# Casting half of the w2 weights on GpSimd, in the queue that loads them

## The chip, the cores and the metric

One Trainium2 chip (trn2), all 8 cores. Every core runs the same program on one batch element of x, and the cores don't exchange data. The metric is the device time of the slowest core, in microseconds.

## What is computed

One layer over x of shape (8, 2048, 2048), in float32:

```python
xn = _layernorm(x, axis=-1)
# attention part: q, k = relu(xn@Wq)/S, relu(xn@Wk)/S; v = xn@Wv; u = silu(xn@Wu)
#   kv = k^T v per head; out = srms_norm(q kv) * u; s = out @ Wo
# feed-forward part, 16 blocks of 512 hidden columns, the top 4 of them per token:
h = jnp.einsum('nf,ibf->nib', xf, W1b)
h = jax.nn.gelu(h, approximate=False) * mask[:, :, None]
y = jnp.einsum('nib,fib->nf', h, W2b)
x = x + s * _silu(y)
```

There are 16 heads of 128. W1 is 8192 x 2048 and W2 is 2048 x 8192. The kernel computes all 16 blocks and multiplies by the mask.

## The kernel before

The instruction order of each engine is written out by hand: `p.e(engine, ...)` appends an instruction to that engine's queue, `p.w(engine, sem, value)` a wait for a semaphore, `p.dma(engine, ..., sem)` a transfer issued from that engine's queue, and `p.wd(engine, token)` a wait until that transfer has landed. Each queue is processed in order. cT, cV, cS and cG count the instructions of TensorE (PE), VectorE (DVE), ScalarE (ACT) and GpSimd (POOL). `p.e` also makes an engine wait for its own last counted instruction.

The stages follow each other: layer norm, transposes and routing; k, v and k^T v (first cast at 615.9 us of the span); the feed-forward part (first matmul at 1313.2); q, u and attention by head (first q matmul at 4495.1); and the output projection (first matmul at 6189.4). The change is in the feed-forward part.

That part runs over two halves of the tokens (`Hh`, 1024 each) and, in each, over eight slabs of 1024 hidden columns. A slab goes like this:

- The mask rows are read (L395, SyncE's queue), spread over the partitions by TensorE (L397) and copied by ScalarE (mbc, L401).
- For each of 8 groups `jc` of 128 hidden columns, two halves of w1 are loaded from SyncE's queue (L410) and cast to bf16 by ScalarE (w1b, L413); TensorE forms hps (L422), ScalarE applies GELU (hm, L426), VectorE multiplies by the mask (L430).
- Then two output column halves `fh`. For each, 16 chunks of w2t (128x512 float32, 256 KB) are loaded into w2ring (L441) and cast to bf16 into w2b[fh] (L445, ScalarE). The loads of fh=0 are issued from SyncE's queue, those of fh=1 from GpSimd's. w2ring has two buffers, one for each `cc`, and both halves share them: a load waits until the previous cast from its buffer is done (`w2cast_slot`).
- When all 16 casts of a half are done, TensorE multiplies: 8 token tiles, 16 matmuls each (yps, L455). VectorE copies (L462) or adds (L464) yps to y_acc.

w2b has a buffer for each half, so fh=1 can be loaded and cast while TensorE multiplies fh=0. At the end of each `Hh` ScalarE applies SiLU to y_acc (L470) and GpSimd issues the stores of it (L473).

The lines of the loading loop, for both halves:

```python
p.w(qeng, cS, w2cast_slot[cc])
dd = p.dma(qeng, lambda e, ...: e.dma_start(out=w2ring[cc][:], in_=w2t_d[...]), qsem)
p.wd("scalar", dd)
if jc == 0 and cc == 0:
    p.w("scalar", cT, w2cons_fh[fh])
p.e("scalar", lambda e, ...: e.copy(out=w2b[fh][:, ...], in_=w2ring[cc][:]), inc=cS)
w2cast_slot[cc] = p.v(cS)
```

Of the kernel before, what the change touches and what calls it, by code (L numbers as in the profile page):

```python
# [92 lines left out]
def build(nc):  # L93
    es = ExitStack()
    p = Prog(nc, es)
# [21 lines left out]
    cT = p.sem("cT")  # L117
    cV = p.sem("cV")
    cS = p.sem("cS")
    cG = p.sem("cG")  # L120
# [172 lines left out]
    for ncx in range(4):  # L293
        par = ncx % 2
        for i in range(NC):
            rs = (ncx * NC + i) % 4
            p.w("sync", cS, wring_cast[rs])
            dd = p.dma("sync", lambda e, i=i, ncx=ncx, rs=rs: e.dma_start(out=wring[rs][:], in_=wk_d[i * 128:(i + 1) * 128, ncx * 512:(ncx + 1) * 512]), dS)
# [5 lines left out]
        for i in range(NC):  # L304
            rs = (ncx * NC + i) % 4
            p.w("sync", cS, wring_cast[rs])
            dd = p.dma("sync", lambda e, i=i, ncx=ncx, rs=rs: e.dma_start(out=wring[rs][:], in_=wv_d[i * 128:(i + 1) * 128, ncx * 512:(ncx + 1) * 512]), dS)
# [51 lines left out]
    w2b = [p3.enter_context(nc.sbuf_tensor(f"w2b{i}", [128, 8 * 1024], BF16)) for i in range(2)]  # L359
    w1ring = [p3.enter_context(nc.sbuf_tensor(f"w1ring{i}", [128, 1024], F32)) for i in range(2)]  # L360
    w1b = [p3.enter_context(nc.sbuf_tensor(f"w1b{i}", [128, 1024], BF16)) for i in range(2)]
    w2ring = [p3.enter_context(nc.sbuf_tensor(f"w2ring{i}", [128, 512], F32)) for i in range(2)]
# [9 lines left out]
    hmmask_done = {}  # L372
    gst_dma = [None, None]
    w2cast_slot = [0, 0]
    w2cons_fh = [0, 0]
    yadd_slot = [0, 0]
    mrow_guard = [0, 0]
# [3 lines left out]
    for Hh in range(2):  # L381
        tok0 = Hh * 1024
        for slab in range(8):
            b0 = slab * 2
            if (Hh, slab) != (0, 0):
                p.w("tensor", cS, gelu_done[(Hh, slab - 1, 7) if slab > 0 else (Hh - 1, 7, 7)])
            p.w("tensor", cS, mask_done[NT - 1])
            for bb in range(2):
                b = b0 + bb
                if bb == 1:  # L390
                    p.w("tensor", cS, p.v(cS))
                for gg in range(2):
                    p.w("sync", cS, mask_done[NT - 1])
                    p.w("sync", cT, mrow_guard[0])
                    mrow_dma = p.dma("sync", lambda e, b=b, gg=gg, tok0=tok0: e.dma_start(out=mrow[0:1, :], in_=maskT[b:b + 1, tok0 + gg * 512: tok0 + (gg + 1) * 512]), dS)  # L395
                    p.wd("tensor", mrow_dma)
                    p.e("tensor", lambda e, gg=gg: e.matmul(hps[0][:, gg * 512:(gg + 1) * 512], onesrb[0:1, :], mrow[0:1, :], start=True, stop=True), inc=cT)  # L397
                    mrow_guard[0] = p.v(cT)
                bcmm = p.v(cT)
                p.w("scalar", cT, bcmm)  # L400
                p.e("scalar", lambda e, bb=bb: e.copy(out=mbc[bb][:], in_=hps[0][:, 0:1024]), inc=cS)  # L401
            mbc_done = p.v(cS)
            p.w("tensor", cS, mbc_done)

            for jc in range(8):
                jg = slab * 8 + jc
                sl = jc % 2
                for hf in range(2):
                    p.w("sync", cS, w1cast[hf])
                    w1dma[hf] = p.dma("sync", lambda e, jg=jg, hf=hf: e.dma_start(out=w1ring[hf][:], in_=w1r_d[jg, :, hf * 1024:(hf + 1) * 1024]), dS)  # L410
                    p.wd("scalar", w1dma[hf])
                    p.w("scalar", cT, w1cons[hf])
                    p.e("scalar", lambda e, hf=hf: e.copy(out=w1b[hf][:], in_=w1ring[hf][:]), inc=cS)  # L413
                    w1cast[hf] = p.v(cS)
                if (Hh * 64 + jg) >= 1:
                    p.w("tensor", cS, gelu_done.get((Hh, slab, jc - 2), gelu_done.get((Hh, slab - 1, jc + 6), 0)))
                for hf in range(2):
                    p.w("tensor", cS, w1cast[hf])
                    for ng in range(2):
                        for ii in range(8):  # L420
                            i = hf * 8 + ii
                            p.e("tensor", lambda e, i=i, ii=ii, ng=ng, sl=sl, hf=hf, tok0=tok0: e.matmul(hps[sl][:, ng * 512:(ng + 1) * 512], w1b[hf][:, ii * 128:(ii + 1) * 128], A[:, i * L + tok0 + ng * 512: i * L + tok0 + (ng + 1) * 512], start=(i == 0), stop=(i == NC - 1)), inc=(cT if (i == NC - 1 and ng == 1) or (ii == 7 and ng == 1) else None))  # L422
                    w1cons[hf] = p.v(cT)
                hmm = p.v(cT)
                p.w("scalar", cT, hmm)
                p.e("scalar", lambda e, jc=jc, sl=sl: e.activation(out=hm[:, jc * 1024:(jc + 1) * 1024], in_=hps[sl][:], func=AF.Gelu), inc=cS)  # L426
                gelu_done[(Hh, slab, jc)] = p.v(cS)
                p.w("vector", cS, gelu_done[(Hh, slab, jc)])
                p.w("vector", cS, mbc_done)
                p.e("vector", lambda e, jc=jc, bb=jc // 4: e.tensor_tensor(out=hm[:, jc * 1024:(jc + 1) * 1024], in0=hm[:, jc * 1024:(jc + 1) * 1024], in1=mbc[bb][:], op=OP.mult), inc=cV)  # L430
                hmmask_done[(Hh, slab, jc)] = p.v(cV)
            hm_ready = p.v(cV)

            for fh in range(2):
                qeng = "sync" if fh == 0 else "gpsimd"
                qsem = dS if fh == 0 else dG
                for jc in range(8):
                    jg = slab * 8 + jc
                    for cc in range(2):
                        p.w(qeng, cS, w2cast_slot[cc])  # L440
                        dd = p.dma(qeng, lambda e, jg=jg, fh=fh, cc=cc: e.dma_start(out=w2ring[cc][:], in_=w2t_d[jg * 128:(jg + 1) * 128, fh * 1024 + cc * 512: fh * 1024 + (cc + 1) * 512]), qsem)  # L441
                        p.wd("scalar", dd)
                        if jc == 0 and cc == 0:
                            p.w("scalar", cT, w2cons_fh[fh])
                        p.e("scalar", lambda e, jc=jc, fh=fh, cc=cc: e.copy(out=w2b[fh][:, jc * 1024 + cc * 512: jc * 1024 + (cc + 1) * 512], in_=w2ring[cc][:]), inc=cS)  # L445
                        w2cast_slot[cc] = p.v(cS)
                w2_ready = p.v(cS)
                p.w("tensor", cV, hm_ready)
                p.w("tensor", cS, w2_ready)
                for t8 in range(8):  # L450
                    sl = t8 % 2
                    p.w("tensor", cV, yadd_slot[sl])
                    for jc in range(8):
                        for fg in range(2):
                            p.e("tensor", lambda e, t8=t8, jc=jc, fg=fg, fh=fh, sl=sl: e.matmul(yps[sl][:, fg * 512:(fg + 1) * 512], hm[:, jc * 1024 + t8 * 128: jc * 1024 + (t8 + 1) * 128], w2b[fh][:, jc * 1024 + fg * 512: jc * 1024 + (fg + 1) * 512], start=(jc == 0), stop=(jc == 7)), inc=(cT if (jc == 7 and fg == 1) else None))  # L455
                    ymm = p.v(cT)
                    p.w("vector", cT, ymm)
                    if slab == 0:
                        if Hh == 1:
                            p.w("vector", cS, silu_mark)  # L460
                            p.dbar("vector", dG)
                        p.e("vector", lambda e, t8=t8, fh=fh, sl=sl: e.tensor_copy(y_acc[:, t8 * D + fh * 1024: t8 * D + (fh + 1) * 1024], yps[sl][:]), inc=cV)  # L462
                    else:
                        p.e("vector", lambda e, t8=t8, fh=fh, sl=sl: e.tensor_tensor(out=y_acc[:, t8 * D + fh * 1024: t8 * D + (fh + 1) * 1024], in0=y_acc[:, t8 * D + fh * 1024: t8 * D + (fh + 1) * 1024], in1=yps[sl][:], op=OP.add), inc=cV)  # L464
                    yadd_slot[sl] = p.v(cV)
                w2cons_fh[fh] = p.v(cT)
        yfin = p.v(cV)
        for t8 in range(8):
            p.w("scalar", cV, yfin)
            p.e("scalar", lambda e, t8=t8: e.activation(out=y_acc[:, t8 * D:(t8 + 1) * D], in_=y_acc[:, t8 * D:(t8 + 1) * D], func=AF.Silu), inc=cS)  # L470
            gdone = p.v(cS)
            p.w("gpsimd", cS, gdone)
            gst_dma[0] = p.dma("gpsimd", lambda e, t8=t8, tok0=tok0: e.dma_start(out=g_d[tok0 + t8 * 128: tok0 + (t8 + 1) * 128, :], in_=y_acc[:, t8 * D:(t8 + 1) * D]), dG)  # L473
        silu_mark = p.v(cS)
# [146 lines left out]
    for f in range(4):  # L621
        for i in range(NC):
            rs = i % 2
            p.w("gpsimd", cS, wo_slot[rs])
            dd = p.dma("gpsimd", lambda e, i=i, f=f, rs=rs: e.dma_start(out=woring[rs][:], in_=wo_d[i * 128:(i + 1) * 128, f * 512:(f + 1) * 512]), dG)
# [107 lines left out]
```

How the kernel before makes its waits and increments, by code:

```python
    def dma(self, eng, fn, q):  # L51
        i = self.val[q + "_i"] % self.NSL
        self.val[q + "_i"] += 1
        sub = f"{q}{i}"
        self.w(eng, sub, self.val[sub])
        self.val[sub] += 16
        h = self.sems[sub]
        self.st[eng].append(lambda e, fn=fn, h=h: fn(e).then_inc(h, 16))
        return (sub, self.val[sub])
# [12 lines left out]
    def w(self, eng, sem, v=None):  # L72
        vv = self.val[sem] if v is None else v
        h = self.sems[sem]
        self.st[eng].append(lambda e, h=h, vv=vv: e.wait_ge(h, vv))
# [1 line left out]
    def e(self, eng, fn, inc=None, k=1, dma=False):  # L77
        if not dma and eng in self.SELF:
            own = self.SELF[eng]
            self.w(eng, own, self.val[own])
            inc, k = own, 1
        if inc is not None:
            h = self.sems[inc]
            self.val[inc] += k
            self.st[eng].append(lambda e, fn=fn, h=h, k=k: fn(e).then_inc(h, k))
        else:
            self.st[eng].append(lambda e, fn=fn: fn(e))
```

## Time and profile before

| | |
|---|---|
| median of 3 runs | 6816.75 us (6816.03 to 6828.14) |
| the profiled execution | 6808.74 us |
| span of its slowest core (core 5) | 6806.7 us (the eight: 6774.2 to 6806.7) |
| TensorE matmul / weight load busy | 3625.9 / 1491.3 us |
| VectorE, ScalarE, GpSimd busy | 1147.3, 1345.2, 481.4 us |
| matmuls yps, L455 (4096) | busy 957.0 us, idle before them 672.7 us |
| casts w2b, L445 (512) | busy 316.2 us |
| loads w2ring, L441 (256 from each queue) | 256 KB each, median 3.3 us from issue to landing |

Read it from the span down: the difference between the profiled execution's time and its span is 2 us, and no engine is busy for much more than half of the span, so the views to look at are those of waits. An engine's idle time before a group of instructions is put down to what released it. The mean duration of a matmul is longer than its share of the time, because matmuls overlap in the pipeline.

### The profile page before, as it was taken

How to read it: one execution, taken by the hardware profiler on the slowest of the kernel's cores; microseconds unless marked ns; L12 is line 12 of the kernel's file. 1: busy time of each engine (PE TensorE's matmuls, PEld its weight loads, DVE VectorE, ACT ScalarE, POOL GpSimd, SP SyncE). 2: the span in 40 equal slices, each digit the busy share in tenths (PEclk: the TensorE clock that was granted, in tenths of full speed). 3: DMA queues.
4: the chain of work that ended last, by engine and by line, in shares of the span. 5: the costliest groups of instructions: out<-in, count | busy, mean ns of one | idle time of the engine just before them, and what ended most of it. 6: DMA issues, size and time to landing. Idle time of an engine off the chain costs nothing.

```text
span 6806.7 us, 48930 instructions; the slowest of 8 cores (6774.2 to 6806.7 us)
## 1 busy us (share of the span) xinstructions
PE 3625.9 (53%) x15250; PEld 1491.3 (22%) x15250; DVE 1147.3 (17%) x1750; ACT 1345.2 (20%) x1923; POOL 481.4 (7%) x747
## 2 busy tenths in 40 slices
PE   2222666766666766556676666653443443434444
PEld 1111333322222322222232222221111111111111
DVE  3342000011011111101111111112213223231000
ACT  2222111122222222222222222221111111110000
POOL 0000000000000000000000000000000000002222
PEclk9999888988888878778888888876665666657777
DMA  1002111022322222332222222320000000002333
GB/s 39 32 25 62 50 50 44 25 87 87 99 88 82 81 89 85 99 120 84 84 84 90 84 84 87 99 74 25 13 25 21 17 25 13 25 13 88 104 103 100
DMA packets 154605, 439.66 MB, mean 65 GB/s; under 512 B 23232, under 2 KB 23232, under 8 KB 150256
## 3 DMA queue, kind: packets, MB, share of 16 engines
q1 hardware_dynamic: 103424, 251.77, 11.9%
q0 software_dynamic: 50928, 184.75, 8.6%
q8 instruction: 129, 2.11, 0.1%
q14 instruction: 124, 1.02, 0.1%
HBM read 402.82 MB, written 33.55 MB: 64 GB/s over the span
## 4 chain that ended last, share of the span: by engine, by line
PE 42%; DMA 25%; ACT 12%; DVE 10%; issue 9%; POOL 2%; ACTq 1%; DVEq 0%; POOLq 0%; SPq 0%
PE hps L422 15%; DMA w2ring<-w2t 12%; PE yps L455 7%; PE qp L530 4%; DMA gst<-gscr 4%; PE kp L322 3%; PE qp L539 3%; DVE srow L584 3%; PE vp L327 3%; ACT w2b L445 2%; ACT w1b L413 2%; ACT hm L426 2%; PE bcp L589 2%; DMA woring<-wo 2%; DMA wring<-wqr 2%
## 5 line engine op out<-in xcount | busy, mean ns | idle before, releaser
L455 PE MATMUL yps<-w2b,hm 128*128 128x512 bf16 x4096 | 957.0, 399 | 672.7 <-ACT w2b L445 672.7
L422 PE MATMUL hps<-A,w1b 128*128 128x512 bf16 x4096 | 1017.1, 412 | 342.9 <-ACT w1b L413 342.9
L455 PEld LDWEIGHTS yps<-w2b,hm 128*128 128x128 bf16 x4096 | 413.9, 102 | 1215.8 <-issue 779.2
L422 PEld LDWEIGHTS hps<-A,w1b 128*128 128x128 bf16 x4096 | 418.6, 104 | 941.7 <-issue 552.8
L643 PE MATMUL sps<-wob,osb 128*128 128x512 bf16 x1024 | 294.2, 454 | 350.3 <-ACT wob L629 209.4
L445 ACT CAST w2b<-w2ring 128x512 bf16<-128x512 f32 x512 | 316.2, 618 | 811.2 <-DMA w2ring<-w2t 805.0
L464 DVE TENSOR_TENSOR y_acc<-y_acc,yps 128x1024 f32<-128x1024 f32 x224 | 273.7, 1222 | 1141.0 <-PE yps L455 1141.0
L530 PE MATMUL qp<-A,wqb 128*128 128x512 bf16 x1024 | 258.3, 420 | 382.7 <-ACT wub L517 382.7
L441 POOL DMA_DIRECT2D w2ring<-w2t x256 | 137.3, 536 | 3709.2 <-ACT w2b L445 3700.2
L589 PE MATMUL bcp<-srow,onesrfs 1*128 1x512 f32 x128 | 130.6, 1121 | 405.2 <-DVE srow L584 405.2
L430 DVE TENSOR_TENSOR hm<-hm,mbc 128x1024 bf16<-128x1024 bf16 x128 | 88.6, 692 | 1427.6 <-ACT hm L426 1427.6
L322 PE MATMUL kp<-wkb,A 128*128 128x512 bf16 x1024 | 241.5, 391 | 152.4 <-ACT wvb L309 152.4
L426 ACT ACTIVATE hm<-hps 128x1024 bf16<-128x1024 f32 x128 | 131.1, 1024 | 893.2 <-PE hps L422 893.2
L413 ACT CAST w1b<-w1ring 128x1024 bf16<-128x1024 f32 x256 | 267.5, 1045 | 49.6 <-DMA w1ring<-w1r 28.6
L539 PE MATMUL qp<-A,wub 128*128 128x512 bf16 x1024 | 223.6, 379 | 14.9 <-ACT qtsb L533 14.9
L327 PE MATMUL vp<-wvb,A 128*128 128x512 bf16 x1024 | 231.5, 379 | 0.0
L643 PEld LDWEIGHTS sps<-wob,osb 128*128 128x128 bf16 x1024 | 111.6, 113 | 533.9 <-issue 462.8
L530 PEld LDWEIGHTS qp<-A,wqb 128*128 128x128 bf16 x1024 | 107.5, 106 | 548.6 <-issue 451.6
L584 DVE RECIPROCAL srow<-srow 1x512 f32<-1x512 f32 x64 | 213.8, 3341 | 80.1 <-ACT srow L581 80.1
L559 DVE COPY attnsb<-ap 128x512 f32<-128x512 f32 x64 | 44.3, 692 | 878.7 <-PE ap L556 871.8
L595 POOL TENSOR_TENSOR osb<-tmp,utsb 128x512 bf16<-128x512 f32 x64 | 73.6, 1150 | 1306.4 <-DVE tmp L592 1306.4
L322 PEld LDWEIGHTS kp<-wkb,A 128*128 128x128 bf16 x1024 | 99.6, 100 | 266.5 <-issue 166.5
(92 smaller groups left out, 2299.1 us busy)
## 6 DMA issues: line engine op xcount, KB each, us to landing
w1ring<-w1r SPq DMA_DIRECT2D x256, 512.0 KB, 4.6
w2ring<-w2t SPq DMA_DIRECT2D x256, 256.0 KB, 3.3
w2ring<-w2t POOLq DMA_DIRECT2D x256, 256.0 KB, 3.3
xtile<-x POOLq DMA_DIRECT2D x16, 1024.0 KB, 6.2
wring<-wk SPq DMA_DIRECT2D x64, 256.0 KB, 4.2
wring<-wv SPq DMA_DIRECT2D x64, 256.0 KB, 4.2
gscr<-y_acc POOLq DMA_DIRECT2D x16, 1024.0 KB, 8.4
wring<-wqr POOLq DMA_DIRECT2D x64, 256.0 KB, 3.6
```

Source lines behind the costliest of these rows:

```text
L322: p.e("tensor", lambda e, i=i, t=t, par=par, sl=sl: e.matmul(kp[sl][:], A[:, i * L + t * 128: i * L + (t + 1) * 128], wkb[par][:, i * 512: ...
L327: p.e("tensor", lambda e, i=i, t=t, par=par, sl=sl: e.matmul(vp[sl][:], A[:, i * L + t * 128: i * L + (t + 1) * 128], wvb[par][:, i * 512: ...
L413: p.e("scalar", lambda e, hf=hf: e.copy(out=w1b[hf][:], in_=w1ring[hf][:]), inc=cS)
L422: p.e("tensor", lambda e, i=i, ii=ii, ng=ng, sl=sl, hf=hf, tok0=tok0: e.matmul(hps[sl][:, ng * 512:(ng + 1) * 512], w1b[hf][:, ii * 128:(i ...
L426: p.e("scalar", lambda e, jc=jc, sl=sl: e.activation(out=hm[:, jc * 1024:(jc + 1) * 1024], in_=hps[sl][:], func=AF.Gelu), inc=cS)
L445: p.e("scalar", lambda e, jc=jc, fh=fh, cc=cc: e.copy(out=w2b[fh][:, jc * 1024 + cc * 512: jc * 1024 + (cc + 1) * 512], in_=w2ring[cc][:]) ...
L455: p.e("tensor", lambda e, t8=t8, jc=jc, fg=fg, fh=fh, sl=sl: e.matmul(yps[sl][:, fg * 512:(fg + 1) * 512], hm[:, jc * 1024 + t8 * 128: jc ...
L464: p.e("vector", lambda e, t8=t8, fh=fh, sl=sl: e.tensor_tensor(out=y_acc[:, t8 * D + fh * 1024: t8 * D + (fh + 1) * 1024], in0=y_acc[:, t8 ...
L530: p.e("tensor", lambda e, h=h, i=i, ng=ng, par=par, sl=sl: e.matmul(qp[sl][:], wqb[par][:, i * 128:(i + 1) * 128], A[:, i * L + ng * 512:i ...
L539: p.e("tensor", lambda e, h=h, i=i, ng=ng, par=par, sl=sl: e.matmul(qp[sl][:], wub[par][:, i * 128:(i + 1) * 128], A[:, i * L + ng * 512:i ...
L584: p.e("vector", lambda e, ng=ng: e.reciprocal(out=srow[0:1, 0:512], in_=srow2[0:1, 0:512]), inc=cV)
L643: p.e("tensor", lambda e, i=i, t=t, sl=sl: e.matmul(sps[sl][:], osb[:, i * L + t * 128: i * L + (t + 1) * 128], wob[:, i * 512:(i + 1) * 5 ...
```

## The change

For fh=1 the cast of each chunk is moved from ScalarE to GpSimd, the engine whose queue also issues the loads of that half. GpSimd's casts count on cG, so each load now waits for the last cast from its buffer on either engine (a new list `w2cast_slot_g`), and TensorE waits for fh=1 on cG. The half fh=0 keeps SyncE's queue and ScalarE's casts. Shapes, buffers and matmuls are as before.

```diff
+    w2cast_slot_g = [0, 0]
...
             for fh in range(2):
                 qeng = "sync" if fh == 0 else "gpsimd"
                 qsem = dS if fh == 0 else dG
+                ceng = "scalar" if fh == 0 else "gpsimd"
+                csem = cS if fh == 0 else cG
                 for jc in range(8):
                     jg = slab * 8 + jc
                     for cc in range(2):
                         p.w(qeng, cS, w2cast_slot[cc])
+                        p.w(qeng, cG, w2cast_slot_g[cc])
                         dd = p.dma(qeng, ...out=w2ring[cc][:], in_=w2t_d[...], qsem)
-                        p.wd("scalar", dd)
+                        p.wd(ceng, dd)
                         if jc == 0 and cc == 0:
-                            p.w("scalar", cT, w2cons_fh[fh])
-                        p.e("scalar", ...e.copy(out=w2b[fh][...], in_=w2ring[cc][:]), inc=cS)
-                        w2cast_slot[cc] = p.v(cS)
-                w2_ready = p.v(cS)
+                            p.w(ceng, cT, w2cons_fh[fh])
+                        if fh == 0:
+                            p.e("scalar", ...e.copy(out=w2b[fh][...], in_=w2ring[cc][:]), inc=cS)
+                            w2cast_slot[cc] = p.v(cS)
+                        else:
+                            p.e("gpsimd", ...e.tensor_copy(w2b[fh][...], w2ring[cc][:]), inc=cG)
+                            w2cast_slot_g[cc] = p.v(cG)
+                w2_ready = p.v(csem)
                 p.w("tensor", cV, hm_ready)
-                p.w("tensor", cS, w2_ready)
+                p.w("tensor", csem, w2_ready)
```

## Rows read from the trace of the kernel before

**Rows 1.** The page, busy time of the engines.

```profile
PE 3625.9 (53%) x15250; PEld 1491.3 (22%) x15250; DVE 1147.3 (17%) x1750; ACT 1345.2 (20%) x1923; POOL 481.4 (7%) x747
```

**Rows 2.** The list of TensorE's waits: total us, times, longest.

```profile
PE yps L455 <- ACT w2b L445: 672.7, 32, 35.4
```

**Rows 3.** Windows of slab 3 of Hh 0.

```profile
core 5: us, PE busy (x) PEld busy (x) DVE busy (x) ACT busy (x) POOL busy (x), PEclk, DMA share, GB/s
1986.90:2022.20 35.30, 0.00 (x0) 0.02 (x1) 0.69 (x1) 10.90 (x17) 0.54 (x1) 0.57 0.43 111
2022.20:2051.70 29.50, 29.48 (x128) 12.83 (x128) 8.55 (x7) 7.42 (x12) 6.43 (x12) 0.94 0.35 109
2051.70:2060.90 9.20, 0.00 (x1) 0.03 (x2) 1.22 (x1) 2.47 (x4) 1.61 (x3) 0.75 0.25 85
2060.90:2091.50 30.60, 30.60 (x129) 13.12 (x129) 8.55 (x7) 0.00 (x0) 0.00 (x0) 0.91 0.00 1
```

**Rows 4.** Timeline of GpSimd, the start of its stream.

```profile
2019.58 0.54 POOL L441 DMA_DIRECT2D w2ring<-w2t  x1 [160.73 <-ACT w2b L445]
```

**Rows 5.** Chain of waits in the same slab: start, us, what.

```profile
2022.58 3.21 DMA w2ring<-w2t
...
2027.15 4.18 DMA w2ring<-w2t
...
2055.44 0.63 ACT w2b L445
...
2056.17 0.50 issue
2056.67 3.23 DMA w2ring<-w2t
...
2060.03 0.63 ACT w2b L445
2060.66 0.24 issue
```

**Rows 6.** Timeline of GpSimd, first issue of the first and last slab.

```profile
1440.93 0.54 POOL L441 DMA_DIRECT2D w2ring<-w2t  x1 [931.11 <-ACT w2b L445]
...
4376.42 0.54 POOL L441 DMA_DIRECT2D w2ring<-w2t  x1 [156.43 <-ACT w2b L445]
```

**Rows 7.** Chain of waits, TensorE's fh=1 matmuls of those slabs.

```profile
1480.24 29.11 PE yps L455 x128
...
4415.15 29.39 PE yps L455 x128
```

**Rows 8.** Groups of instructions by line.

```profile
L445 ACT CAST w2b<-w2ring 128x512 bf16<-128x512 f32 x512 | 316.2, 618 | 811.2 <-DMA w2ring<-w2t 805.0
...
L654 POOL TENSOR_TENSOR ost<-sgt,xst 128x512 f32<-128x512 f32 x64 | 80.5, 1258 | 347.0 <-DVE sgt L650 347.0
...
L595 POOL TENSOR_TENSOR osb<-tmp,utsb 128x512 bf16<-128x512 f32 x64 | 73.6, 1150 | 1306.4 <-DVE tmp L592 1306.4
```

**Rows 9.** Timeline of ScalarE and SyncE around the slab's end.

```profile
2094.27 1.01 ACT L401 CAST mbc<-hps 128x1024 bf16<-128x1024 f32 x1 [33.62 <-PE hps L397]
...
1970.38 48.21 SPq L441 DMA_DIRECT2D w2ring<-w2t  x16
```

**Rows 10.** The loads L441 that GpSimd issues.

```profile
DMA to landing us min/median/max: 3.2/3.3/5.1
```

**Rows 11.** Timeline of the last stage, VectorE and GpSimd.

```profile
6285.49 0.69 DVE L650 TENSOR_TENSOR sgt<-sps,gst 128x512 f32<-128x512 f32 x1 [6.69 <-DMA gst<-gscr]
...
6286.45 1.26 POOL L654 TENSOR_TENSOR ost<-sgt,xst 128x512 f32<-128x512 f32 x1 [5.09 <-DVE sgt L650]
...
6287.65 0.55 POOL L639 DMA_DIRECT2D xst<-x  x1
```

**Rows 12.** Timeline of VectorE beside the fh=0 matmuls, first and last of eight.

```profile
2027.69 1.22 DVE L464 TENSOR_TENSOR y_acc<-y_acc,yps 128x1024 f32<-128x1024 f32 x1 [38.75 <-PE yps L455]
...
2051.86 1.22 DVE L464 TENSOR_TENSOR y_acc<-y_acc,yps 128x1024 f32<-128x1024 f32 x1 [2.23 <-PE yps L455]
```

More of the change, by code:

```diff
@@ L440, in build @@
                         p.w(qeng, cS, w2cast_slot[cc])
+                        p.w(qeng, cG, w2cast_slot_g[cc])
                         dd = p.dma(qeng, lambda e, jg=jg, fh=fh, cc=cc: e.dma_start(out=w2ring[cc][:], in_=w2t_d[jg * 128:(jg + 1) * 128, fh * 1024 + cc * 512: fh * 1024 + (cc + 1) * 512]), qsem)
-                        p.wd("scalar", dd)
+                        p.wd(ceng, dd)
                         if jc == 0 and cc == 0:
-                            p.w("scalar", cT, w2cons_fh[fh])
-                        p.e("scalar", lambda e, jc=jc, fh=fh, cc=cc: e.copy(out=w2b[fh][:, jc * 1024 + cc * 512: jc * 1024 + (cc + 1) * 512], in_=w2ring[cc][:]), inc=cS)
-                        w2cast_slot[cc] = p.v(cS)
-                w2_ready = p.v(cS)
+                            p.w(ceng, cT, w2cons_fh[fh])
+                        if fh == 0:
+                            p.e("scalar", lambda e, jc=jc, fh=fh, cc=cc: e.copy(out=w2b[fh][:, jc * 1024 + cc * 512: jc * 1024 + (cc + 1) * 512], in_=w2ring[cc][:]), inc=cS)
+                            w2cast_slot[cc] = p.v(cS)
+                        else:
+                            p.e("gpsimd", lambda e, jc=jc, fh=fh, cc=cc: e.tensor_copy(w2b[fh][:, jc * 1024 + cc * 512: jc * 1024 + (cc + 1) * 512], w2ring[cc][:]), inc=cG)
+                            w2cast_slot_g[cc] = p.v(cG)
+                w2_ready = p.v(csem)
                 p.w("tensor", cV, hm_ready)
-                p.w("tensor", cS, w2_ready)
+                p.w("tensor", csem, w2_ready)
                 for t8 in range(8):
```

## The prediction, made before the changed kernel was run

> **What bounds the kernel now.** I read the page first. TensorE is busy for 3625.9 us of 6806.7, GpSimd (POOL) for 481.4 [rows 1], so no engine is full and the time is made of waits. The largest row in the list of TensorE's waits is 672.7 us in 32 waits for a w2b cast of ScalarE (L445) [rows 2]. The 32 are the two column halves (fh 0 and 1) of 16 slabs, and the change touches half of them.
>
> Next the windows of one slab (Hh 0, slab 3) [rows 3]. TensorE does nothing from 1986.9 to 2022.2, while the fh=0 half of w2 is loaded and cast; it multiplies for 29.5 us; it waits 9.2 us more for the fh=1 half; it multiplies for 30.6 us; then the next slab begins. So fh=1 is loaded behind the fh=0 matmuls, but the cover is too short by 9.2 us: **the fh=1 stream already ends last in this stage**, and whatever lengthens it goes to the end time in full.
>
> Then how that stream runs. In this stage POOL only issues, 0.54 us each, the first at 2019.58 [rows 4]; ScalarE casts. While it casts one chunk, the other slot's transfer is in flight, so two overlap. The chain of waits shows a cast that begins at 2055.44 and ends at 2056.07, and the slot's next issue at 2056.67, 0.60 later. It shows the period of one slot: 0.50 ahead of the issue, 3.23 from issue to landing, some 0.1, 0.63 for the cast, and from one cast to the next on its slot 4.59 us, in which two chunks are done [rows 5]. From POOL's first issue to TensorE's start on fh=1 are 39.31 us in the first slab, 38.73 in the last [rows 6, 7]; the same difference taken in all 16 slabs sums to 640.7, a mean of 40.04 us, or 2.50 us a chunk.
>
> **The change part by part.**
>
> *ScalarE loses 256 casts* of 0.618 us, 158 us of its work [rows 8]. Worth nothing: after its last fh=1 cast its next instruction in order is the mbc copy (L401), which waits for matmuls that stand behind the fh=1 matmuls in TensorE's queue. It sat idle for 33.6 us before it in this slab [rows 9]. It can't pass that wait, so the w1b casts behind it don't come earlier either. Were this cover gone, the casts would cost what they cost now, inside the 40.04.
>
> *POOL gains 256 casts, in the queue that also issues the loads.* This is the step that decides. For each chunk the program puts on POOL: wait for the slot, issue, **wait for the landing of this very chunk**, cast. The queue is in order, so the issue for the other slot, free as it is, stands behind the landing and the cast of this one. The ring keeps two buffers but one transfer in flight. A chunk then costs the sum, not half of it:
> - issue to landing: for POOL's loads of this tensor 3.2 / 3.3 / 5.1 us (min / median / max), the 0.54 of issue inside [rows 10]. I take 3.3. Alone in flight it can't be under 3.2; the chain of this slab has eight pieces of POOL's transfers, 3.21 to 4.18, with a mean of 3.47 [rows 5], my upper bound.
> - landing to the start of the cast: ScalarE starts 0.13 us after it (2059.90 to 2060.03) [rows 5]. POOL starts its multiplication 0.27 us after the VectorE instruction that releases it ends (6285.49 + 0.69 = 6286.18, to 6286.45) [rows 11]. I take 0.3; the bounds are 0.1 and 0.3.
> - the cast, 128x512 f32 to bf16, which no POOL row of before shows. From above: POOL's two-input operations of this size, 1.15 and 1.26 us [rows 8]. From below: ScalarE's cast, 0.618. The nearest row in kind is POOL's own (same engine, same elements, one operand more), and one operand less should take something off; I take 0.9.
> - the cast to the next issue: in the last stage POOL's load starts at 6287.65, 0.06 us before the multiplication that began at 6286.45 ends [rows 11], so the dispatch of an issue hides behind the operation ahead of it. 0. The 0.60 us seen between ScalarE's cast and the issue is a wait across engines, which this order doesn't have.
>
> Sum: 3.3 + 0.3 + 0.9 = 4.5 us; sixteen of them 72.0; plus 0.25 from the last cast to TensorE, as now (2060.65 to 2060.90): 72.25. Against 40.04 that is 32.2 us a slab more, and in 16 slabs **515 us**.
>
> [...]
>
> *The start of the fh=1 stream* doesn't move. The wait on w2cast_slot is for ScalarE's fh=0 cast of jc=7, as now, so POOL's first issue stays where it is (2019.58 in this slab). The first cast's wait on TensorE (w2cons_fh) is for the previous slab's matmuls, long done.
>
> *SP* gets a wait on cG ahead of the fh=0 loads. Its first of this slab is issued at 1970.38 [rows 9], long after the fh=1 matmuls of the slab before have started, and those themselves wait for the last POOL cast. Already met: nothing. The mrow and w1 loads stand ahead of it in SP's queue and don't see it.
>
> *Behind POOL's waits in its queue* are the y_acc stores (L473) at the end of each Hh; they wait for SiLU, which waits for the fh=1 matmuls anyway. Nothing new.
>
> *What is late next.* TensorE's wait for fh=1 grows in this slab from 9.2 to about 40 us (72.25 less the 2.6 + 29.5 that cover it), and everything behind it (mbc, w1 casts, the next slab) shifts whole. A clock effect of the longer pause: before fh=0 TensorE pauses 35.3 us and its 128 matmuls then take 29.48 us at a mean granted clock of 0.94 of the 2.4 GHz level; before fh=1 it pauses 9.2 us and they take 30.60 at 0.91 [rows 3]. A longer pause is thus not dearer; up to 1.1 us a slab, 18 us in all, either way. I take 0.
>
> The profiled execution took 6808.74 us (span 6806.7). With 515 it would be 7324; the median of the runs is 8 us above it, so 7332, and I say **7330**. Ends: with 3.2 + 0.1 + 0.62 = 3.92 a chunk, 62.7 + 0.25, the change is +367 (7184); with 3.47 + 0.3 + 1.26 = 5.03, 80.5 + 0.25, it is +651 (7468).
>
> **The rivals.**
>
> *A. The POOL cast is dearer than its two-input neighbours, or VectorE holds it up.* VectorE does eight y_acc additions of 1.22 us in the time of fh=0's matmuls [rows 12]. If each held a POOL cast back for its whole length, that is 9.8 us a slab, 156 in all: 7488. Should the cast be twice a two-input row (2.5 us), 256 times 1.6 more: 7740. For it: POOL's operation is unseen. Against it: each addition reads yps from PSUM, and POOL's two-input rows bound the work. The Trainium skill (SBUF — State Buffer, Who interferes with whom) lets a VectorE operation hold up GpSimd when it reads two inputs from SBUF or runs in a two-port mode; the additions have one input there, so by that rule nothing would be added. No row of before has an arithmetic operation of POOL beside these additions. Chance 0.11.
>
> *B. Two transfers stay in flight.* If POOL's issues were to run ahead of its casts, a pair would cost 3.3 + 0.3 + 0.9 + 0.6 = 5.1, 2.55 a chunk, 41.05 us a slab: +16, 6833, hardly to be told from no change. For it: the ring has two slots and the waits on them are met. Against it: the landing wait is an instruction of the same queue, ahead of the next issue. Chance 0.03.
>
> *C. Faster: the fh=1 stream leaves ScalarE's tail.* If POOL loaded and cast fh=1 beside ScalarE's fh=0 casts, the pause ahead of fh=1 would go: 16 times the 9.2 of this slab is 147, so 6670. It decides once a chunk costs POOL under 40.04/16 = 2.50 us, or once it may start early. Against it: both halves share the two slots of w2ring, POOL's first issue waits for the last fh=0 round, and a transfer alone takes 3.2. Chance 0.03.
>
> *D. Nothing changes because the cover is long enough.* The windows exclude it: the stream is already 9.2 us late. It stands with B.
>
> **How the numbers follow.** Forecast 0.83, A 0.11, B 0.03, C 0.03. The likeliest own range is 7184 to 7468. For 8 in 10 I round its lower end to 7180 (B and C lie far below and are left out) and take the upper into the lock form of A, 7500. About 0.2%, 14 us, is what a measurement of this kernel can tell from no change. Faster is C, 0.03; within 0.2% is most of B, 0.02; slower is the rest, 0.95.
>
> **What the profile after would show.** Right: casts on POOL in strict turn with its issues, start to start about 4.5 us, never two issues without a cast between; TensorE's wait for fh=1 (then on POOL) about 40 us a slab, some 640 us in all, with the other half, on ScalarE, unchanged near 35; the fh=0 and fh=1 matmuls near 30 us each; ScalarE's wait before the first mbc about 103 us, from its last fh=0 cast (2022.0) to 2094.3 + 30.9. The single terms can be read: landing (3.3), landing to cast (0.3), cast (0.9). Wrong: two POOL issues in a row (B), POOL's first issue before ScalarE's last fh=0 casts (C), or POOL casts whose spacing is wider beside the additions than in the pause after them (A).

## The result, and the profile after

The changed kernel is slower: 1.0651 times the kernel before, 95% interval 1.0580 to 1.0721, or about +440 us on 6817, that is some 7261. In some executions of either kernel the cores of one die ran at a lower granted clock and longer (the medians of all ten, 7320.9 us and 6884.4, hold such runs), and neither the ratios nor the spans compared below count them. The profiled execution took 7246.67 us (span 7244.7), 438 more than that of before, on core 1. The line numbers have moved: the load, L441 before, is L445, ScalarE's cast L450, GpSimd's L453, the matmul L463.

The list of TensorE's waits after, which answers to [rows 2]:

```profile
PE yps L463 <- POOL w2b L453: 568.1, 16, 38.2
PE yps L463 <- ACT w2b L450: 534.1, 16, 34.5
```

The one row has become two. Sixteen waits are on ScalarE (fh=0), as before; sixteen are now on GpSimd (fh=1), 35.5 us each in the mean, where the fh=1 waits of before have a mean of 9.2. Together they are 1102.2, 429.5 more than 672.7. That is the whole loss but some 9 us.

The windows of slab 1, which answer to [rows 3]:

```profile
core 1: us, PE busy (x) PEld busy (x) DVE busy (x) ACT busy (x) POOL busy (x), PEclk, DMA share, GB/s
...
1652.30:1682.80 30.50, 30.50 (x128) 13.02 (x128) 8.55 (x7) 0.00 (x0) 8.04 (x14) 0.91 0.19 61
1682.80:1718.70 35.90, 0.04 (x2) 0.05 (x2) 1.22 (x1) 0.00 (x0) 9.81 (x17) 0.53 0.20 66
1718.70:1748.50 29.80, 29.80 (x129) 12.93 (x129) 8.55 (x7) 0.00 (x0) 0.00 (x0) 0.93 0.00 1
```

The third stretch of [rows 3], 9.2 us, is 35.9 here. In it ScalarE does nothing and TensorE next to nothing (0.04 us), the DMA engines are busy for 0.20 of it, and POOL alternates. GpSimd's timeline shows how:

```profile
1650.99 0.54 POOL L445 DMA_DIRECT2D w2ring<-w2t  x1 [155.68 <-ACT w2b L450]
1655.52 0.61 POOL L453 CAST w2b<-w2ring 128x512 bf16<-128x512 f32 x1 [4.00 <-DMA w2ring<-w2t]
1656.17 0.54 POOL L445 DMA_DIRECT2D w2ring<-w2t  x1
...
1713.77 0.61 POOL L453 CAST w2b<-w2ring 128x512 bf16<-128x512 f32 x1 [2.89 <-DMA w2ring<-w2t]
1714.42 0.54 POOL L445 DMA_DIRECT2D w2ring<-w2t  x1
1717.82 0.61 POOL L453 CAST w2b<-w2ring 128x512 bf16<-128x512 f32 x1 [2.87 <-DMA w2ring<-w2t]
```

Issue, cast, issue, cast, never two issues in a row. The issue begins 0.03 us after the cast ahead of it ends (1655.52 + 0.61 to 1656.17). The chain of waits gives the rest of a turn:

```profile
1668.80 0.62 POOL w2b L453
1669.42 0.02 issue
1669.45 3.21 DMA w2ring<-w2t
...
1672.84 0.62 POOL w2b L453
```

4.04 us for one chunk, where [rows 5] has 4.59 for two. From 3.21 us after the issue to the cast are 0.18. The instructions by tile and by line:

```profile
L453 POOL CAST w2b<-w2ring x256: 609/613/616, 1432.7 to 4838.2; 128x512 bf16<-128x512 f32 x128
...
DMA to landing us min/median/max: 3.2/3.2/4.2
```

The cast takes 0.613 us wherever it stands; shortest and longest are 7 ns apart.

### The profile page after: what moved, and what is told of

The parts are those of the page before. It is cut to its first block, busy times and chain, and to the rows that moved or that the text cites. A ratio compares the mean times of both kernels' runs of the same rounds, so it can differ in the third digit from the quotient of the medians.

```text
span 7244.7 us, 49442 instructions; the slowest of 8 cores (7195.1 to 7244.7 us)
## 1 busy us (share of the span) xinstructions
PE 3633.9 (50%) x15250; PEld 1493.6 (21%) x15250; DVE 1147.3 (16%) x1750; ACT 1186.7 (16%) x1667; POOL 638.2 (9%) x1003
## 4 chain that ended last, share of the span: by engine, by line
PE 39%; DMA 29%; ACT 10%; DVE 9%; issue 8%; POOL 4%; ACTq 0%; DVEq 0%; POOLq 0%; SPq 0%
DMA w2ring<-w2t 17%; PE hps L423 14%; PE yps L463 7%; DMA gst<-gscr 4%; PE qp L538 4%; PE kp L322 3%; PE qp L547 3%; DVE srow L592 3%; PE vp L327 3%; POOL w2b L453 2%; ACT w1b L414 2%; ACT hm L427 2%; PE bcp L597 2%; DMA woring<-wo 2%; DMA wring<-wur 2%
## 5 line engine op out<-in xcount | busy, mean ns | idle before, releaser
L463 PE MATMUL yps<-w2b,hm 128*128 128x512 bf16 x4096 | 959.1, 399 | 1102.2 <-POOL w2b L453 568.1
L463 PEld LDWEIGHTS yps<-w2b,hm 128*128 128x128 bf16 x4096 | 415.1, 102 | 1646.3 <-issue 1210.6
L445 POOL DMA_DIRECT2D w2ring<-w2t x256 | 137.3, 536 | 3227.8 <-ACT w2b L450 3212.1
L402 ACT CAST mbc<-hps 128x1024 bf16<-128x1024 f32 x32 | 32.4, 1012 | 1461.6 <-PE hps L398 1461.5
L453 POOL CAST w2b<-w2ring 128x512 bf16<-128x512 f32 x256 | 157.0, 613 | 755.2 <-DMA w2ring<-w2t 755.2
L450 ACT CAST w2b<-w2ring 128x512 bf16<-128x512 f32 x256 | 158.1, 617 | 353.2 <-DMA w2ring<-w2t 349.0
```

The costliest lines, as they stand in the source:

```text
L453: p.e("gpsimd", lambda e, jc=jc, fh=fh, cc=cc: e.tensor_copy(w2b[fh][:, jc * 1024 + cc * 512: jc * 1024 + (cc + 1) * 512], w2ring[cc][:]), ...
```

## The experiments

Where no ratio is given I compare spans of cores with the 6774 to 6807 us of the eight cores of the kernel before, its fastest run on the same occasion (6820.1 us), and TensorE's waits, which say directly how late a stream ended. The edits of 1 and 7 are shown in outline.

**1. Two in flight, casts on GpSimd.**

```diff
-  for each chunk k of fh=1:  load(k);  wait for landing(k);  cast(k)
+  load(0); load(1)
+  for each chunk k of fh=1:  wait for landing(k);  cast(k);  load(k + 2)
```

> Changed kernel, but GpSimd issues the loads of chunks 0 and 1 first, and that of chunk k+2 behind the cast of chunk k: casts still on GpSimd, loads still in its queue, two transfers in flight. My theory (the order of waits in the queue costs the time, not the cast): a slot's period is 3.3 landing + 0.25 + 0.61 cast + 0.03 = 4.2 us for two chunks, 2.1 a chunk, 33.8 us a slab against 40.0 before; TensorE's wait for fh=1 falls from 35.5 to about 3 us, and the kernel is about 100 us FASTER than the one before. Rival (arithmetic on GpSimd is itself dear here, or slows its issues): it stays slower than before, up to the +420 us of the change.

Measured: cores 0 to 3 6797.5 to 6809.9 us at a granted clock of 0.797 to 0.799, and a fastest run of 6822.3 us against 6820.1. That is the kernel before within some 25 us, not 100 us faster. The loss of the change is gone; the gain that I expected didn't come. GpSimd's timeline of core 1 and TensorE's wait (core 3) show why:

```profile
1641.30 0.61 POOL L461 CAST w2b<-w2ring 128x512 bf16<-128x512 f32 x1 [0.97 <-DMA w2ring<-w2t]
1642.54 0.54 POOL L445 DMA_DIRECT2D w2ring<-w2t  x1 [0.62 <-POOL w2b L461]
1643.39 0.61 POOL L461 CAST w2b<-w2ring 128x512 bf16<-128x512 f32 x1 [0.32 <-DMA w2ring<-w2t]
1644.62 0.54 POOL L445 DMA_DIRECT2D w2ring<-w2t  x1 [0.62 <-POOL w2b L461]
```

```profile
PE yps L473 <- POOL w2b L461: 149.4, 16, 12.9
```

The wait is 9.3 us a slab, as before. Each issue starts 0.62 us after the cast ahead of it, not 0.03: here load(k + 2) needs the slot of the newest cast, in the changed kernel it needs that of the one before. A slot's turn is then 3.3 + 0.2 + 0.6 + 0.6 = 4.7 and a little queueing (1637.79 to 1642.54 to 1647.79 in its chain: 4.75 and 5.25), 2.5 a chunk. The theory stands on the main point; its term for the issue was wrong. Experiment 6 tests that term.

**2. One in flight, casts on ScalarE** (the kernel before with a single wait changed).

```diff
-  p.w(qeng, cS, w2cast_slot[cc])
+  p.w(qeng, cS, w2cast_slot[cc] if fh == 0 else max(w2cast_slot))
```

> Kernel before, casts all on ScalarE, with one edit: each fh=1 load from GpSimd's queue also waits for ScalarE's cast of the chunk ahead of it, so that one transfer is in flight. No work on GpSimd. My theory: 3.3 landing + 0.13 + 0.62 cast + 0.60 to the next issue = 4.65 us a chunk, 74.7 us a slab against 40.0, +34.6 us in each of 16, about +550 us. Rival (the engine of the cast is what matters): no change from before.

Measured: 7338 to 7361 us on cores 0 to 5, some 565 more than before; TensorE's wait for both halves 1241.3, 568.6 more than 672.7 [rows 2], 35.5 us a slab:

```profile
PE yps L455 <- ACT w2b L445: 1241.3, 32, 47.1
```

So the loss comes without one instruction of arithmetic on GpSimd. It is even larger than that of the change, because here each issue also waits 0.6 us for ScalarE's release. The rival is refuted.

**3. The same turns, started earlier** (fh=1 lands in the w1ring buffers).

```diff
+  wr = w2ring[cc] if fh == 0 else w1ring[cc]
-  p.w(qeng, cS, w2cast_slot[cc])
-  p.w(qeng, cG, w2cast_slot_g[cc])
+  p.w(qeng, cS, w2cast_slot[cc] if fh == 0 else w1cast[cc])
+  if fh == 1: p.w(qeng, cG, w2cast_slot_g[cc])
   # load into wr[:, 0:512], cast from it; the w1 loads also wait for w2cast_slot_g[hf]
```

> Changed kernel, GpSimd's queue still strictly in turn (one transfer in flight), but the fh=1 chunks land in the first 512 columns of the two w1ring buffers, which are idle in this stage, and so wait only for the slab's last w1 casts, not for the last fh=0 casts; the w1 loads wait for these GpSimd casts too. My theory (a turn of 4.2 us costs only because the stream starts late and ends last): it starts about 41 us earlier, 67.5 us of stream end some 5 us before the fh=0 matmuls do, TensorE's wait for fh=1 is about 0, and the kernel is 147 us faster than before, less up to 40 us if two streams slow each other's transfers. Rival (a serial stream costs in full wherever it starts): near the +420 us.

Measured: 6657.5 to 6678.7 us on cores 0 to 3, some 115 faster than before, where 107 to 147 were expected, and the fastest run is 6710.2 against 6820.1. TensorE's waits of core 3:

```profile
PE yps L466 <- ACT w2b L453: 578.7, 16, 38.5
PE yps L466 <- POOL w2b L456: 5.6, 4, 3.6
```

The wait for fh=1 is gone (5.6 us in all), while the stream has become longer: in slab 1 from 1589.34 to 1663.96, 74.6 us against 67, and fh=0, beside it, costs 36.2 us a slab instead of 33 to 34. The longer turns themselves cost nothing once they end under cover; what they do cost is the 2 to 3 us a slab by which fh=0 beside them became longer.

**4. Loads from SyncE, casts on GpSimd.**

```diff
-  qeng = "sync" if fh == 0 else "gpsimd"
-  qsem = dS if fh == 0 else dG
+  qeng = "sync"
+  qsem = dS
```

> Changed kernel, casts of fh=1 on GpSimd, but their loads issued from SyncE's queue, as those of fh=0. My theory (landing wait and next issue must not share a queue): two in flight again, 3.2 landing + 0.25 + 0.61 + 0.1 = 4.15 us for two chunks, about 33.5 us a slab, TensorE's wait for fh=1 about 3 us, about 100 us faster than before. Rival (GpSimd casts as such, or contention with VectorE's additions): slower than before.

Measured: 6682.8 to 6715.8 us on cores 0 to 3, some 90 faster than before, and a fastest run of 6721.2 against 6820.1. TensorE's wait for fh=1, core 3:

```profile
PE yps L463 <- POOL w2b L453: 57.4, 15, 5.8
```

3.6 us a slab. Every cast of fh=1 is on GpSimd, as in the changed kernel. Only the queue of the loads differs, and the sign turns.

This run gains where experiment 1, which also has two in flight, doesn't. The chain of core 3 shows one difference:

```profile
1639.55 0.62 POOL w2b L453
1640.17 0.02 issue
...
1640.29 3.02 DMA w2ring<-w2t
```

SyncE's issue starts 0.12 us after the cast that frees its buffer ends; over the fh=1 loads of this core the median is 0.13. GpSimd's issue in experiment 1 starts 0.62 after. Half a microsecond less on each slot's turn is an estimated 0.25 us a chunk, or 4 of the 5.7 us a slab that lie between 9.3 and 3.6; the rest isn't traced.

**5. Both halves on GpSimd, in turns, ahead of time.**

```diff
-  qeng = "sync" if fh == 0 else "gpsimd"      (and qsem, ceng, csem alike)
-  p.w(qeng, cS, w2cast_slot[cc])
+  qeng, qsem, ceng, csem = "gpsimd", dG, "gpsimd", cG
   # every cast is GpSimd's; ahead of the stage GpSimd waits for the stage before
```

> Both halves of w2 loaded and cast by GpSimd in its own queue, still in strict turn (one transfer in flight). GpSimd then waits for no ScalarE cast, only for the matmuls that free each half of w2b, so it runs ahead into the next slab's w1 phase. My theory (only a stream that ends last costs): 32 turns of 4.2 us are 134 us, and from the end of one slab's fh=0 matmuls to the start of the next slab's there are 30 + 11 + 95 = 136 us, so both waits of TensorE for w2 (35 and 9 us a slab before) nearly vanish: about 16 x 44 = 700 us faster than before, less some 40 in the first slab and 40 to 100 if the w1 loads are slowed, 6150 to 6250. Rival (a serial GpSimd stream costs in full): 32 x (4.2 - 2.5) x 16 = 870 us slower than before.

Measured: 0.9226 times the kernel before, 95% interval 0.9150 to 0.9302, about 6290 us on 6817; cores 4 to 7 of its profile 6232.3 to 6265.0. It beats both kernels. TensorE's timeline and waits, core 5:

```profile
2047.71 56.89 PE L462 MATMUL yps<-w2b,hm 128*128 128x512 bf16 x256 [2.47 <-DVE hm L434]
```

```profile
PE hps L401 <- DMA mrow<-maskT: 158.1, 48, 9.1
...
PE yps L462 <- POOL w2b L452: 48.8, 2, 31.3
...
PE yps L462 <- DVE hm L434: 39.9, 16, 2.7
```

The 256 matmuls of both halves run in one piece, and are released by the mask of hm, no longer by w2. Of the waits for w2 two are left, ahead of the fh=1 matmuls in the first slab of each half Hh (17.5 and 31.3 us). There GpSimd's stream starts late: at 1307.44, when it may enter the stage, and at 2582.70, behind the y_acc stores in its own queue. A stream of one transfer in flight, twice as long as in the changed kernel, costs nearly nothing. The gain is about 530 to 550, not 570 to 670: the mask rows now land among the w2 transfers, and TensorE's waits for them, 97.9 us before, are 158.1; the two left waits are 48.8.

**6. A wait for the newest cast.**

```diff
-  p.w(qeng, cG, w2cast_slot_g[cc])
+  p.w(qeng, cG, w2cast_slot_g[cc] if fh == 0 else max(w2cast_slot_g))
```

> Changed kernel, one edit: each fh=1 load also waits, through the semaphore, for GpSimd's newest cast, which stands just ahead of it in the same queue. The order of instructions is the same. In the changed kernel the issue starts 0.03 us after the cast ends; in the run with two in flight, where it waits for the newest cast, 0.62 us after. My theory (the wait for a semaphore that has only just risen costs about 0.6 us ahead of an issue): +0.6 x 256 = +150 us on the changed kernel, TensorE's wait for fh=1 from 35.5 to 45 us, about +570 on the kernel before. Rival (the 0.62 came from two transfers in flight or from the order): as the changed kernel, +420.

Measured: 1.0856 times the kernel before (1.0799 to 1.0914), so about 2% or 140 us above the changed kernel's 1.0651 (1.0580 to 1.0721; the two intervals don't meet), where 150 were expected. GpSimd's timeline and TensorE's wait:

```profile
1661.73 0.61 POOL L453 CAST w2b<-w2ring 128x512 bf16<-128x512 f32 x1 [4.51 <-DMA w2ring<-w2t]
1662.96 0.54 POOL L445 DMA_DIRECT2D w2ring<-w2t  x1 [0.62 <-POOL w2b L453]
```

```profile
PE yps L463 <- POOL w2b L453: 736.0, 16, 49.9
```

46.0 us a slab against 35.5. The order of the instructions is the same; the queue is in order anyway; the wait by itself makes 0.03 us into 0.62. The rival is refuted.

**7. In pairs.**

```diff
-  load(k); wait for landing(k); cast(k)
+  load(k); load(k + 1); wait, cast(k); wait, cast(k + 1)
```

> Changed kernel, fh=1 in pairs on GpSimd: issue, issue, landing and cast, landing and cast. My theory: a pair takes 0.6 to the second issue + 3.4 landing + 0.25 + 0.61 + 0.03 = 4.9 us, 2.45 a chunk, 39.5 us a slab against 40.0 before and 67.5 in the changed kernel: TensorE's wait for fh=1 about 9 us and the time of the kernel before, within 20 us, with every cast on GpSimd. Rival (GpSimd's casts, not the turns, are what costs): near +420 us.

In the profiled execution the mean granted clock was 0.735 to 0.757, and the fh=0 matmuls took 33.3 us on core 3 and 31.7 on core 5, against 29.8, so its span says little; the wait says more. In another run cores 4 to 7 had a clock of 0.793 to 0.795 and took 6861.2 to 6882.8 us, some 40 more than the 6802.2 to 6860.6 of these cores in the kernel before on that occasion, where 20 at most were expected. Timeline of core 5, wait of core 3:

```profile
1657.33 1.16 POOL L445 DMA_DIRECT2D w2ring<-w2t  x2
1661.38 1.36 POOL L461 CAST w2b<-w2ring 128x512 bf16<-128x512 f32 x2 [2.89 <-DMA w2ring<-w2t]
1662.78 1.16 POOL L445 DMA_DIRECT2D w2ring<-w2t  x2
```

```profile
PE yps L471 <- POOL w2b L461: 135.5, 16, 13.5
```

8.5 us a slab there, 10.8 on core 5. A pair takes 5.45 us (1657.33 to 1662.78), 2.7 a chunk, not 2.45: two transfers issued together land later than 3.4 us (3.6 in the mean). At the usual 29.8 us of cover its wait would be an estimated 12 us, which is 3 a slab or 45 in all more than before and agrees with those 40. Most of the loss is gone, as expected, by a reordering within the one queue.

Read together, TensorE's wait for fh=1, in us a slab, where GpSimd's queue issues the loads:

| transfers in flight | cast on ScalarE | cast on GpSimd |
|---|---|---|
| two | 9.2 (before) | 9.3 (experiment 1) |
| one, issue waits for the newest cast | 45 (experiment 2) | 46 (experiment 6) |
| one, no such wait | not run | 35.5 (the change) |

The engine of the cast makes about one microsecond; the number in flight makes 36 where the issue waits for the newest cast, and 26 in the change, whose issue doesn't.

## Why the prediction was right

Direction and mechanism were right, and the time lay in the range, nearer its lower end: 515 us were forecast and about 440 measured, because two terms of the sum were too large. Point by point:

- **The queue holds one transfer in flight.** Shown: by the timeline after, by experiment 2 (the loss without GpSimd's arithmetic) and by 1, 4 and 7 (GpSimd's arithmetic without the loss).
- **The fh=1 stream ends last, so its length goes to the end in full.** Shown: 429.5 us more wait and 438 us more span; and by 3 and 5, in which the stream is as slow or slower but under cover.
- **The size.** The stream from GpSimd's first issue to TensorE's start has a mean of 66.8 us over the 16 slabs (first 1429.10 to 1495.56, last 4773.39 to 4839.08), against 72.25 predicted and 40.04 before: 16 x 26.8 = 429, not 515. Per chunk 4.16, not 4.5. The mis-sized terms: the cast, 0.61 for 0.9 (0.29 x 256 = 74 us); landing to cast, 0.19 for 0.3 (28 us). Cast to issue, put at 0, gives back some 17: its median is 0.03 us, its mean 0.07. Issue to landing was right, with a mean of 3.29 for 3.3. My ground for 0.9, nearness to POOL's two-input rows, was poor: those take about twice the 0.613 us of the cast. The Trainium skill (GPSIMD Engine Reference, Performance versus the Vector engine) puts GpSimd's bodies of up to two operations at 1.03 cycles an element and its two-input addition at about 2.6. At the 1.2 GHz that the Trainium skill gives GpSimd (Trainium Kernel Development and Optimization, NeuronCore Architecture), that is an estimated 0.44 and 1.11 us for the 512 elements of a partition, without the cost of starting an instruction. The traces have 0.613, and 1.15 and 1.26, a little above each.
- **Cast to next issue at 0.** Right for this kernel (0.03), but my reason, that a wait across engines is what costs 0.60, was too narrow. Experiments 1 and 6 show 0.62 for a wait on GpSimd's own newest cast too. What counts for an issue of GpSimd is whether the semaphore has already risen when its queue comes to the wait.
- **ScalarE's freed casts are worth nothing.** Shown: its longest wait ahead of mbc is 102.1 us after (103 predicted), 99.2 in slab 1.
- **No change of TensorE's clock worth counting.** The fh=1 matmuls after a pause of 35.9 us took 29.8 us at a mean granted clock of 0.93, and 29.9 in the mean of the 16 slabs, as in the kernel before (30.0).
- **Rival A** (a dear cast, or VectorE holding it up): refuted. All casts take 0.609 to 0.616 us, and the 52 that overlap an addition on core 1 take 0.613 or 0.614. That agrees with the rule that the prediction took from the Trainium skill (SBUF — State Buffer, Who interferes with whom), by which these additions, with one input in SBUF, add nothing.
- **Rival B** (two in flight): not what the changed kernel does, but experiment 1 built it, and its price of 2.5 to 2.55 a chunk and the time of the kernel before was right.
- **Rival C** (an early stream is faster): not what the change does, since the shared ring ties the stream to ScalarE's last round. Experiment 3 built it, with other buffers, and gained about 115 of its 147 us.

## What to carry to other kernels

When the work on a landed chunk moves to the engine whose queue issues the loads, the wait for the landing moves ahead of the next issue, and a ring of two buffers holds one transfer. Issue ahead of that wait, or from another queue, and on GpSimd see that the issue doesn't wait for the instruction just ahead of it. Before shortening a stream, look whether it can start earlier: loads and casts in turns of 4.2 us or more, begun a stage ahead (experiment 5), beat by 8% the kernel that takes 2.5 us a chunk but loads them only where they are needed.

## What the hardware showed that I had not expected

- A wait that is met only at the moment costs GpSimd about 0.6 us ahead of a load's issue (0.62 after its own cast, 0.60 after ScalarE's), and one that is met already costs nothing (0.03). This holds ahead of an issue only: ahead of its cast the wait for a landing costs 0.19, and in experiment 7, where two casts follow each other and the second waits for the first, 0.14 lies between them (1.36 for the two). SyncE's issue pays 0.13 (experiment 4).
- GpSimd casts 128x512 from f32 to bf16 in 0.613 us, as fast as ScalarE (0.617), while its two-input operations of the size take 1.15 to 1.26.
- A hold-up such as rival A feared exists, but elsewhere. In experiment 3 a cast met VectorE's mask multiplication, which reads two inputs from SBUF; timeline of core 3:

```profile
1597.29 0.69 DVE L432 TENSOR_TENSOR hm<-hm,mbc 128x1024 bf16<-128x1024 bf16 x1 [8.83 <-ACT hm L428]
1597.39 1.07 POOL L456 CAST w2b<-w1ring 128x512 bf16<-128x512 f32 x1 [3.08 <-DMA w1ring<-w2t]
```

  The multiplication ends at 1597.98, the cast 0.48 us later, 1.07 long instead of 0.61. Nine of this core's 256 casts overlap such a multiplication. In four the multiplication began first or at the same moment, and the cast took 0.92 to 1.17 us; in the other five the cast began first and took 0.613, and three of the multiplications took 0.83 to 1.09 us instead of 0.69. No other cast was longer than 0.63 us. In experiment 5, where the two streams run side by side, it is rare: VectorE's 128 multiplications went from 692 to 707 ns in the mean, the 512 casts from 613 to 617.
